# The first variance as two fp32r products of parts made by POOL, with new orders on every engine

## The diff under test

For groups from 3 on, POOL copies the first square into fp32r (`high_square`) and subtracts that copy from the square (`low_square`), and TensorE multiplies both parts by the fp32r copy of the averaging matrix. In the loop TensorE's first centring is of group t, its hidden products 0 to 5 are of group t-3 and 6 and 7 of group t-4. The loop runs from 4 to 11 in place of 3 to 11. The lists of DMA issues, POOL, ACT, DVE and TensorE are new in fill, loop and drain.

```diff
+        s_hi = sb("s_hi", [128, WIN], F32R)
+        s_lo = sb("s_lo", [128, WIN], F32R)
+        mean_r = sb("mean_r", [128, 128], F32R)
-        LOOP_FROM, LOOP_TO = 3, 12
+        LOOP_FROM, LOOP_TO = 4, 12
...
# POOL
+            def high_square(d):
+                pool.wait_ge(sqr[0], d + 1)
+                pool.wait_ge(var[0], d)
+                pool.tensor_copy(s_hi[:, :], sq[0][:, :]).then_inc(sh_ready, 1)
+            def low_square(d):
+                pool.wait_ge(sh_ready, d - SPLIT_FROM + 1)
+                pool.tensor_tensor(s_lo[:, :], sq[0][:, :], s_hi[:, :].bitcast(F32),
+                                   ALU.subtract).then_inc(sl_ready, 1)
             def iteration(t):
-                a, c, n = t + 1, t - 1, t - 2
-                add(pool, n, 2)
-                fold_halves(n)
-                full_h(t + 2)
-                low_h(t + 2)
-                low_inputs(t + 3)
-                add(pool, c, 1)
-                scale(a, 0)
-                scale(a, 1)
+                a, d, c, m, f = t + 1, t, t - 1, t - 3, t - 4
+                full_h(d)
+                low_h(d)
+                low_inputs(a)
+                high_square(d)
+                low_square(d)
+                fold_halves(f)
+                scale(c, 0)
+                scale(c, 1)
+                add(pool, m, 1)
+                add(pool, m, 2)
...
# ACT
             def square(g, which, src):
                 act.wait_ge(cen[which], g + 1)
-                after(act, var[which], g)
+                if which == 0 and g > SPLIT_FROM:
+                    act.wait_ge(sl_ready, g - SPLIT_FROM)
+                else:
+                    after(act, var[which], g)
...
# DVE
+                dve.tensor_copy(mean_r[:, :], meanof).then_inc(set_norm, 1)
...
# TensorE
             def variance(g, which, dst):
+                if which == 0 and g >= SPLIT_FROM:
+                    pe.wait_ge(sl_ready, g - SPLIT_FROM + 1)
+                    pe.matmul(dst[:, WIN:2 * WIN], mean_r[:, :], s_hi[:, :], start=True, stop=False)
+                    pe.matmul(dst[:, WIN:2 * WIN], mean_r[:, :], s_lo[:, :], start=False,
+                              stop=True).then_inc(var[0], 1)
+                    return
                 pe.wait_ge(sqr[which], g + 1)
                 pe.matmul(dst[:, WIN:2 * WIN], meanof, sq[which][:, :], start=True, stop=True).then_inc(var[which], 1)
...
             def fill():
...
                 first_centre(2)
-                gate(0)
-                variance(2, 0, bank_b)
                 scores(1, 0)
                 scores(1, 1)
-                hidden(0, 0)
-                hidden(0, 1)
-                conv(3, range(4, 6))
-                conv(3, range(6, 8))
                 conv(3, range(8, 10))
+                variance(2, 0, bank_b)
                 conv(3, range(10, 12))
-                turn_weights(0)
-                hidden(0, 2)
-                hidden(0, 3)
                 turn_p(1, 0)
                 turn_p(1, 1)
+                hidden(0, 0)
+                turn_weights(0)
...
             def iteration(t):   # new, whole
+                a, d, c, n, m, f = t + 1, t, t - 1, t - 2, t - 3, t - 4
+                expert_out(f, 1)
+                turn_p(n, 0)
+                hidden(f, 6)
+                turn_p(n, 1)
+                conv(d, range(10, 12))
+                hidden(f, 7)
+                turn_weights(m)
+                expert_out(f, 2)
+                attend(n)
+                expert_out(f, 3)
+                queries_keys(c)
+                values(c)
+                second_centre(n)
+                conv(a, range(0, 2))
+                hidden(m, 0)
+                variance(n, 1, bank_s[0])
+                hidden(m, 1)
+                conv(a, range(2, 4))
+                hidden(m, 2)
+                first_centre(d)
+                conv(a, range(4, 6))
+                gate(n)
+                hidden(m, 3)
+                conv(a, range(6, 8))
+                scores(c, 0)
+                scores(c, 1)
+                hidden(m, 4)
+                variance(d, 0, bank_b)
+                hidden(m, 5)
                 conv(a, range(8, 10))
+                expert_out(m, 0)
```

More of the change, by code:

```diff
@@ new lines, in drain @@
+            def drain():
+                full_h(12)
+                low_h(12)
+                low_inputs(13)
+                high_square(12)
+                low_square(12)
+                fold_halves(8)
+                scale(11, 0)
+                scale(11, 1)
+                add(pool, 9, 1)
+                full_h(13)
+                low_h(13)
+                add(pool, 9, 2)
+                low_inputs(14)
+                high_square(13)
+                low_square(13)
+                fold_halves(9)
+                scale(12, 0)
+                scale(12, 1)
+                add(pool, 10, 1)
+                low_inputs(15)
@@ L697, in drain @@
-            def drain():
-                turned(11, 0)
+            def iteration(t):
+                a, d, c, n, m, f = t + 1, t, t - 1, t - 2, t - 3, t - 4
+                square(m, 1, bank_s[0])
+                high_queries(n)
+                relu(f, 0)
+                log_variance(m, 1, bank_s[0])
+                inverse_deviation(m, 1, xn2_ready)
+                relu(f, 1)
+                square(c, 0, bank_b)
+                high_tokens_2(m)
+                relu(f, 2)
+                relu(f, 3)
+                exps(n, 0)
+                exps(n, 1)
+                gate_exp(m)
+                log_variance(c, 0, bank_b)
+                relu(f, 4)
+                inverse_deviation(c, 0, xn_ready)
+                relu(f, 5)
+                high_tokens(c)
+                turned(n, 0)
+                turned(n, 1)
+                relu(f, 6)
+                relu(f, 7)
+                later_taps(d)
+                high_inputs(a)
+                high_keys(c)
+                rectify(d)
@@ new lines, in drain @@
+            def drain():
+                square(9, 1, bank_s[0])
+                high_queries(10)
+                relu(8, 0)
+                log_variance(9, 1, bank_s[0])
+                inverse_deviation(9, 1, xn2_ready)
+                relu(8, 1)
+                square(11, 0, bank_b)
+                high_tokens_2(9)
+                relu(8, 2)
+                relu(8, 3)
+                exps(10, 0)
+                exps(10, 1)
+                log_variance(11, 0, bank_b)
+                inverse_deviation(11, 0, xn_ready)
+                gate_exp(9)
+                relu(8, 4)
+                relu(8, 5)
+                high_tokens(11)
+                turned(10, 0)
+                turned(10, 1)
+                relu(8, 6)
+                relu(8, 7)
+                high_inputs(13)
+                later_taps(12)
+                high_keys(11)
+                rectify(12)
+                square(10, 1, bank_s[0])
+                high_queries(11)
+                relu(9, 0)
+                log_variance(10, 1, bank_s[0])
+                inverse_deviation(10, 1, xn2_ready)
+                square(12, 0, bank_b)
+                relu(9, 1)
+                relu(9, 2)
+                high_tokens_2(10)
+                relu(9, 3)
+                exps(11, 0)
+                exps(11, 1)
+                log_variance(12, 0, bank_b)
+                gate_exp(10)
+                inverse_deviation(12, 0, xn_ready)
+                relu(9, 4)
+                relu(9, 5)
+                high_tokens(12)
+                turned(11, 0)
+                turned(11, 1)
+                relu(9, 6)
+                relu(9, 7)
+                high_inputs(14)
+                later_taps(13)
+                high_keys(12)
+                square(11, 1, bank_s[0])
+                rectify(13)
+                high_queries(12)
+                log_variance(11, 1, bank_s[0])
+                inverse_deviation(11, 1, xn2_ready)
+                relu(10, 0)
+                relu(10, 1)
+                high_tokens_2(11)
+                high_inputs(15)
+                square(13, 0, bank_b)
@@ L699, in drain @@
                 relu(10, 2)
-                turned(11, 1)
                 relu(10, 3)
[L702 to L713, removed]
+                exps(12, 0)
@@ new lines, in iteration @@
+                largest(m)
+                recip(n, 0)
+                difference(m)
+                masked_recip(n, 0)
+                indices(m)
+                recip(n, 1)
+                index_values(m)
+                denominator(m)
+                masked_recip(n, 1)
+                weigh(f, 0)
+                normalise(c)
+                one_hot(m)
+                weights(m)
+                both_weights(m)
+                low_tokens_2(m, 1)
+                low_tokens(c, 0)
@@ new lines, in drain @@
+            def drain():
+                recip(10, 0)
+                largest(9)
+                masked_recip(10, 0)
+                difference(9)
+                indices(9)
```

(207 more changed lines are left out.)

657 lines of the change are left out of this document (252 added, 405 removed).

## The program it belongs to

```python
# x: (32, 256, 128); a window of 8 taps, D = 64, 8 experts of 128, top 2
out = einsum('blfd,fd,fdk->blk', windows(x), filt, W); h = relu(out + b_k)      # (32, 248, 64)
def attn(s):                                            # one head over each sequence
    q, k, v = s @ Wq.T + bq, s @ Wk.T + bk, s @ Wv.T + bv
    row_mask = (q[:, :, 0] != 0) & (k[:, :, 0] != 0)
    prob = where(mask, softmax(where(mask, q @ k.T * D**-0.5, -1e9)), 0)
    return (prob @ v) @ Wo.T + bo
def ffn(s):                                             # all experts computed, two are kept
    w, idx = top_k(s @ Wg + bg + bias, 2); combine = (one_hot(idx) * softmax(w)).sum(1)
    hid = relu(einsum('td,edh->teh', s, W1) + b1)
    return einsum('ted,te->td', einsum('teh,ehd->ted', hid, W2) + b2, combine)
h = h + attn(layernorm(h))                              # the first normalisation
h = h + ffn(layernorm(h))                               # the second
```

## Where the time went without the edit

| what | value |
|---|---|
| median of 3 runs | 298.49 us (297.68 to 299.7) |
| the profiled execution, its time | 298.87 us |
| its span | 297.1 us |
| PE busy | 280.8 us, 95% |
| DVE busy | 240.4 us, 81% |
| ACT busy | 236.7 us, 80% |
| POOL busy | 124.2 us, 42% |

### Profiler output for the unedited kernel

How to read it: one execution, slowest core, us unless ns; L and a number is a source line. 1 busy time by engine, 2 the same in 40 slices (tenths; PEclk the granted TensorE clock), 3 DMA queues, 4 the chain that set the end, 5 groups by cost and what they waited for, 6 DMA issues and landing times.

```text
span 297.1 us, 6250 instructions
## 1 busy us (share of the span) xinstructions
PE 280.8 (95%) x1737; PEld 200.9 (68%) x1737; DVE 240.4 (81%) x891; ACT 236.7 (80%) x549; POOL 124.2 (42%) x125
## 2 busy tenths in 40 slices
PE   8776989999999999999999999999999999999993
PEld 7554667777776867677777768676776666655572
DVE  2475486989897989989898989898898989895656
ACT  3448588988989898998989898988987789886761
POOL 2304025273636455462736264554634253406051
PEclk9997799999999999999999999999999999999999
DMA  6430107034252516062442525260623424242301
GB/s 182 115 87 17 38 3 197 14 100 127 72 155 71 160 49 154 30 157 71 103 125 71 157 71 156 60 168 5 161 64 73 104 84 109 79 113 72 87 19 34
DMA packets 12786, 27.58 MB, mean 93 GB/s; under 512 B 3152, under 2 KB 5456, under 8 KB 12752
## 3 DMA queue, kind: packets, MB, share of 16 engines
q1 hardware_dynamic: 12464, 26.91, 34.3%
q10 hardware_dynamic: 288, 0.28, 0.3%
HBM read 20.85 MB, written 2.27 MB: 78 GB/s over the span
## 4 chain that ended last, share of the span: by engine, by line
PE 70%; DVE 11%; issue 6%; DMA 5%; POOL 3%; ACT 3%; POOLq 1%; SPq 0%; DVEq 0%; ACTq 0%
PE bank_y L1489 15%; PE bank_a L1400 13%; PE bank_h L1473 8%; PE bank_h L1474 7%; PE bank_s L1535 5%; PE bank_s L1428 4%; PE bank_s L1417 4%; PE bank_s L1496 3%; PE bank_b L1500 2%; DVE acc L895 2%; PE bank_s L1556 2%; PE bank_s L1500 2%; DMA kk<-kk 2%; PE bank_b L1546 1%; DMA cb<-weights 1%
## 5 line engine op out<-in xcount | busy, mean ns | idle before, releaser
L508 ACT ACTIVATE hid<-bank_h,col 128x496 f32<-128x496 f32 x128 | 84.0, 673 | 10.2 <-PE bank_h L1474 8.6
L387 POOL TENSOR_TENSOR p<-p,rmask 124x496 f32<-124x496 f32 x32 | 32.5, 1018 | 98.6 <-DVE rmask L938 98.5
L1489 PE MATMUL bank_y<-hid,w_sb 128*64 128x248 f32 x508 | 63.7, 380 | 0.7 <-ACT hid L508 0.6
L1473 PE MATMUL bank_h<-xs,w_hi 128*128 128x496 f32 x128 | 57.0, 446 | 0.6 <-ACT hid L508 0.2
L895 DVE SCALAR_TENSOR_TENSOR acc<-bank_y,col,cb 128x248 f32<-128x248 f32 x127 | 53.3, 468 | 3.3 <-PE bank_y L1489 1.3
L1474 PE MATMUL bank_h<-xs,w_lo 128*128 128x496 f32 x128 | 49.4, 386 | 0.0
L1489 PEld LDWEIGHTS bank_y<-hid,w_sb 128*64 128x64 f32 x508 | 33.2, 136 | 23.7 <-issue 10.3
L1473 PEld LDWEIGHTS bank_h<-xs,w_hi 128*128 128x128 f32 x128 | 24.1, 189 | 11.1 <-issue 8.3
L499 ACT ACTIVATE p<-bank_s,nmax 124x248 f32<-124x248 f32 x64 | 29.3, 468 | 1.8 <-DVE nmax L927 1.6
L415 POOL TENSOR_TENSOR x_lo<-x,x_hi 128x512 fp32r<-128x512 f32 x16 | 20.6, 1289 | 14.5 <-ACT x_hi L567 14.4
L275 POOL TENSOR_TENSOR total<-acc 128x496 f32<-128x496 f32 x16 | 20.2, 1264 | 14.2 <-DVE acc L895 14.0
(11 more groups left out here) (128 smaller groups left out, 587.8 us busy)
## 6 DMA issues: line engine op xcount, KB each, us to landing
cb<-weights SPq DMA_DIRECT2D x60, 248.0 KB, 4.0
kk<-kk SPq DMA_DIRECT2D x16, 248.0 KB, 3.0
x<-xt SPq DMA_DIRECT2D x15, 256.0 KB, 3.6
out<-h SPq DMA_DIRECT2D x16, 124.0 KB, 3.7
w_sb<-w SPq DMA_DIRECT2D x3, 256.0 KB, 4.0
wtok_sb<-wtok SPq DMA_DIRECT2D x1, 256.0 KB, 2.7
x<-xt ACTq DMA_DIRECT2D x1, 256.0 KB, 3.9
weights<-ct_sb SPq DMA_DIRECT2D x15, 15.5 KB, 1.4
```

Of the source, the lines that this page charges most:

```text
L387: pool.tensor_tensor(p_sb[b][0:HALF, :, :], p_sb[b][0:HALF, :, :], rmask[0:HALF, b, :].unsqueeze(2).to_broadcast([HALF, 2, WIN]), ALU.mult ...
L508: act.activation(hid[e][:, :], bank_h[s][:, 0:TOK], ACT.Relu, bias=col[:, C_B1 + e:C_B1 + e + 1]).then_inc(hid_ready[s], 1)
L1473: pe.matmul(bank_h[e % 2][:, 0:TOK], w1_hi[:, e, :], xs[m % 2][:, :], start=True, stop=False)
L1489: last = pe.matmul(dst[b * D:b * D + D, :], w2_sb[:, 2 * p + s, :], hid[2 * p + s][:, b * WIN:(b + 1) * WIN], start=True, stop=True)
```

## Measured

The edit saved 1.4% of the run time.

The changed kernel takes 294.38 us (median of 6 runs, 293.01 to 294.56) against 298.37 us for the kernel before (median of 6). The ratio is 0.9859 with a 95% interval of 0.9829 to 0.9888: 4.0 us or 1.4% faster. The profiled execution took 294.56 us, its span is 292.7 us against 297.1.

The account below looks back on a forecast made before the run. The prediction took TensorE to bound the kernel where the change acts. From 298.5 us it took 2.3 for the cheaper variance, added 1 for the fill and took 1 for the drain: 296.2 us, range 292.5 to 300.5.

Parts of the forecast that it names:

- one microsecond each way for fill and drain: Outside the loop: starting the experts later takes filler from the fill, 1 us lost, and gives the drain 1 us back.
- TensorE bounds the loop: Steady stretch, 132 to 150 us: TensorE busy 17.96 of 18 us, so time saved there shortens the round one for one.
- The product is worth 0.18 us a round: First variance on TensorE: 0.42 us in float32 becomes an fp32r pair at 0.24, saving 2.3 us over 13 groups.
- The loop's new order is worth nothing beside that: TensorE's loop: switches between float32 and fp32r work stay at six a round in both orders; no gain was priced.
- POOL has room for the two new operations: POOL, busy 9.42 of 18 us: two added operations a group at 0.72 us, some 1.4 us a round, fit.
- the danger: Loop: POOL's longer chain, with DVE and ACT, stalls TensorE 0.3 us a round, 4 us; slower by over 1%: 0.11.

Follow-up runs that it names:

- the kernel with the split and the small moves: Kernel before, its first hidden product moved later, variance of groups 4 to 12 from POOL's two parts and placed later, ACT's logarithm later: 311.77 us, ratio 1.042.

## Review

### Why the prediction was right, and where its sum was off

The forecast was 296.2 us with a range of 292.5 to 300.5; 294.38 was measured. It summed 2.3 us for the cheaper product (0.18 us for 13 groups), nothing for the loop's new order, and one microsecond each way for fill and drain. It gave 0.49 to a change within 1% and 0.40 to faster by more than 1%; 1.4% faster came. A round is in what follows the time from one first centring on TensorE to the next, a mean of eight in the loop.

**TensorE bounds the loop: right.** In the kernel before, TensorE is busy 17.96 of 18 us in the steady stretch, in the changed kernel 18.00, and the round fell from 16.29 to 15.94 us. Before, some 0.2 us of each round was counted as busy and was a wait, as told below.

**The product is worth 0.18 us a round: right.** With the new orders and POOL's parts kept, but one float32 product in place of the pair, the round took 16.12 us against 15.94, 0.18 us more. The 0.18 holds a seventh switch, since at its new place the float32 product stands between fp32r products. That kernel took 295.71 us, 0.9919 of the kernel before (0.988 to 0.9959) against 0.9859 for the whole change; the difference of 0.006 is 1.8 us, where 13 groups at 0.18 make 2.3. The two intervals overlap, so the rounds carry this point and not the times.

**The loop's new order is worth nothing beside that: wrong, and this is the term that was mis-sized.** The prediction counted the switches between float32 and fp32r work and found six in both orders, and the count is right. It didn't look at steps that are too long though no engine is shown idle. One lay in every round of the kernel before: the first hidden product of a group began 0.43 us after the last of the group before, where 0.22 is usual, and 0.11 us after DVE had ended the last low part of its tokens. It was started too early. Putting it behind the second half of the scores, with nothing else changed in the kernel before, gave a round of 16.08 us, 0.21 less, and 296.8 us, ratio 0.9945 (0.9911 to 0.9979). The new order puts the experts further behind the second normalisation, and over the eight rounds of its trace the step after such a product is at most 0.23 us in all places but one (0.31), against 0.40 to 0.46 at this place before. With the product still float32 it is worth 0.17 us a round (16.29 to 16.12), about the same size. That this 0.17 is that wait and nothing else is an inference from the size and the missing step; inside the new order the wait was not put back.

**POOL has room for the two new operations: true for its load, and too short a view.** POOL is busy 10.22 of 18 us in the steady stretch, so it has room; its two new operations took 1.3 us a group, where 1.4 was priced, and in the changed kernel TensorE never waits for the low part. But what POOL runs, and when, decides how long small DVE operations take. DVE makes two masks of four elements a partition each, the key mask and the mask, just before the gate's logits. Over the eight traces 109 of them start while a POOL operation is running, and 105 end 0.02 or 0.03 us after it; the other four met only its last tenth of a microsecond. It took 0.65 us for the key mask in the kernel before (ended 133.57, POOL's sum 133.55), 0.36 in the changed kernel (130.29 and 130.27), 0.71 for the mask with the new orders and no parts on POOL (131.03 and 131.01), 1.20 with the parts made in the old order (141.65 and 141.63). Free of POOL, or with POOL starting second, it takes 0.15 to 0.17. The Trainium skill says, in "SBUF — State Buffer", section "Who interferes with whom", that a DVE instruction with two SBUF inputs contends with a GpSimd instruction that reads SBUF, and that whoever issues first holds the shared pair of ports for the whole instruction. By that rule the mask, which reads two SBUF tiles, waits for POOL's end where POOL was first; the traces agree, with those numbers. The key mask has one SBUF input and is held too; of the form it belongs to, `tensor_scalar`, the same section of the Trainium skill says that it can take the shared pair in a 2-port mode.

**The main cause.** The change is 4.0 us faster mainly because the loop's round is 0.35 us shorter, 2.8 us over the eight rounds, and that has two parts of about equal size: 0.18 us from the cheaper product and 0.17 from the new order, in which the hidden products no longer wait for DVE. The order's part is lost if POOL's work falls on the masks. The new orders with the old product and without POOL's parts took 298.55 us, no gain at all (ratio 1.001, 0.9983 to 1.0037), at 16.47 us a round: POOL's sum of the experts' two halves fell on the mask, the gate's logits, which DVE makes behind it, came late, and the scores on TensorE waited for them. Two edits remove that separately. Keeping POOL's parts, unused, brought 16.12 us a round; moving the two masks behind the logits and a low part on DVE brought 16.03 us and 295.79 us. So the parts on POOL bring 0.35 us a round by their timing alone in these orders, and that gain is an accident of this order: with the masks moved, the float32 product does as well without it. That the forecast still came near is in part luck: it left out the order's gain, and it did not see that the same orders lose 0.35 us a round when POOL runs something else beside the masks.

**Without the new orders the split loses: the danger was named, and priced too low.** The prediction named the chain from the square over POOL's two operations to the variance as a danger that could stall TensorE by 0.3 us a round. In the old orders the split makes the round 1.4 us longer: 313.5 us in one run, a round of 17.70, with 9.8 us of waits for POOL's low part. Moving the variance behind that chain took the wait away and not the loss: 311.77 us and 17.76 us a round, with the mask held up for 1.20 us. In the kernel with the split alone the mask was held up as long. So the waits for the low part are not shown to be the cause of the 1.4 us; what the two kernels share is the held mask, and which of the two effects sets the round stays open.

**Fill and drain: the drain gave back about the one microsecond priced; the one that the fill should lose is not shown.** Outside the eight rounds the changed kernel gains 1.2 us by the medians. From 222 us to the end TensorE stands 5.7 us instead of 7.2, because expert work that came from the fill takes the place of idle time. So the stretch from the centring of group 12 to the last product, with more work in it, takes 96.20 us with the new orders and the float32 product against 96.25 before, and 95.52 in the changed kernel. In the fill single executions differ by more than the price. The changed kernel gets to the centring of group 3 1.9 us earlier than the kernel before, at a mean granted clock of 0.90 against 0.93, and the same order of TensorE with the float32 product gets there 3.8 us earlier, at 0.96. By the steady steps it does about 3 us less of TensorE's work until then (an estimate: four hidden products and two expert outputs fewer, two steps of convolution more). Its idle time up to 60 us is 9.5 us instead of 8.5, but the kernel before with one line of its loop moved, whose fill is the same, stands 9.4 us. No run undid the fill or the drain by itself.

The sum by what was measured: in the traces the eight rounds are 2.8 us shorter (1.4 by the product, 1.4 by the order), the part up to the centring of group 4 is 0.95 shorter and the part behind that of group 12 is 0.6, with 4.4 us for the span and 4.0 for the time.

### What to carry to other kernels

Where an engine is shown busy all the time, look for steps that are longer than the usual one between two instructions of the same kind: here the records of pipelined products hid a wait of 0.2 us a round, and one moved line gave it back. When work is given to POOL, read which DVE operations start while POOL is running, before and after, small ones whose inputs all lie in SBUF above all, and put those whose result is urgent where POOL is quiet. A part of a change that looks like pure cost can carry the gain by its timing, so undo it both ways, once with its work left out and once with its work kept and unused.

### What the runs showed of the hardware that was not expected

Four elements a partition took DVE between 0.16 and 1.20 us, by POOL's timing alone, and the same kernel repeats its value in every round (1.197 to 1.202 us in all eight rounds of the loop in the kernel with the split and the small moves). The profile shows this as busy time of DVE and not as a wait.

Who starts first decides, and it works both ways. In the changed kernel the mask that starts 0.02 us before POOL's low part takes 0.16 us. POOL's copy of the square takes 0.72 us in the eight rounds in which a DVE sum with both inputs in SBUF has started 0.2 us before it (129.35 to 130.02 us beside POOL's copy from 129.55), and 0.39 in the other five groups. The logits, whose first input lies in PSUM, keep their 0.18 or 0.19 us in all 61 places in the eight traces where they start while POOL is running.

The granted clock of the fill differs between kernels whose order of the fill on TensorE is the same. In the four kernels with the new orders TensorE is idle for 1.7 to 2.3 us between 38 and 42 us, mostly waiting for POOL's scaled `p`. In the profiled execution with the float32 product and POOL's parts kept, the clock stays at its upper level of 2.4 GHz behind that; in the one with the masks moved it is at the lower, 1.2 GHz, for all of 42 to 46 us:

```profile
42.00:44.00 2.00, 1.91 (x9) 0.88 (x9) 1.44 (x5) 0.28 (x1) 0.00 (x0) 0.50 0.00 0
44.00:46.00 2.00, 2.00 (x8) 1.57 (x7) 0.57 (x2) 0.50 (x1) 0.82 (x1) 0.50 0.00 0
```

The centring of group 3 starts at 47.34 us in the first and at 50.27 in the second, 2.9 us apart, 0.4 of it already there when TensorE's wait for `p` ends near 39 us; the changed kernel lies between at 49.19. So single spans of these kernels differ by more than the product is worth, and only the rounds and the medians tell them apart: the profiled span with the float32 product is 292.7 us, that of the changed kernel too. By the centring of group 4 the changed kernel's execution is 2.1 us behind, at granted clock 0.50 in 42 to 44 us where the other has 1.00, and its rounds and its end win that back. Filling the idle time in the fill was not tried.
